# A perceiver layer on one core: cross attention's outputs stay on chip, and the output projection moves into the last batch

## The chip, the cores and the metric

The kernel runs on one core of a Trainium2 chip. The metric is the time of one execution on the device in microseconds (us), median of several runs; lower is better.

## The reference, cut to what matters

x is 8 batches of 64 tokens of width 512 (512 tokens, four token tiles of 128). One layer is cross attention over 1601 context tokens with 16 heads, then self attention with relative distances, then a low-rank attention with a mixture of experts. The change touches only the seam of the first two:

```python
def _L0_xattn_ref(Q, K, V, mask, ...):
    ...
    out = jnp.einsum('bhqk,bhkd->bhqd', attn, v)
    out = out.transpose(0, 2, 1, 3).reshape(Q.shape[0], -1, D_MODEL)
    return out @ WO_w.T + WO_b
...
x = x + _L0_xattn_ref(_layernorm(x), ctx_1024, ctx_1024, mask, ...)
x = x + _L0_attn_ref(_layernorm(x), ...)
```

So the attention outputs are multiplied with WO, WO's bias and x are added (this sum is x1), and x1 is normed token by token before the projections of self attention.

## The kernel before, in words

The program is a chain of stages; each is a block in which every engine has its own list of instructions, and semaphores order them. A block ends when all engines are through.

Cross attention works on batches (64 tokens) and on head pairs. A batch has eight iterations p = 0 to 7, one for each pair. Lists of steps written out by `batch_steps` and `iteration` give all engines the same order:

- S (scores): TensorE multiplies the pair's queries with the keys (L720), and ScalarE reads the result out of PSUM (L518).
- M: VectorE masks and takes the maximum (L619). E: ScalarE's exponential (L526). H: ScalarE's fp16 high half (L534). L: VectorE's low half (L586).
- SP turns each half with a DMA transposition (L440, `turn`), the high half of pair p in iteration p and the low half in iteration p + 1.
- PV: TensorE multiplies the turned halves with the values, first the high half (L736), then the low half (L741). It is the last step of the next iteration. O and D: ScalarE (L544) and VectorE (L647) scale and write the pair's output, two pieces of 64x32, an iteration later again.
- K and V jobs: TensorE projects keys and values (L693) into a ring of three PSUM banks, ScalarE writes the high half (L504, L508), VectorE the low half (L586). In each batch these jobs are spread over the iterations, for the next batch too; the last batch has none after iteration 5.

D writes into `out_b`, a tile for two batches of 64 tokens. SP stores a batch to memory (`scratch_attn`) in iteration 1 of the next one (L445), the last one at the end (L488), and context loads (L108) for the next batch follow in iterations 0 to 3.

`project_stage` loads the outputs back with woT, x and the bias, then the three weights w2q, w2k, w2v and the embeddings (L895 to L902), all in SP's one queue; POOL loads the other rows. TensorE turns the outputs (L816, sixteen transposes), ScalarE copies them with WV's bias (L992), TensorE makes four products, one for each token tile (L823), VectorE adds them to x plus bias (L1023, L1027) and takes statistics (L787), then `Norm` gives h. h is turned (L816), copied (L1035) and multiplied with w2q; ScalarE takes the products out (L1000), after a cast of the embeddings (L996), and then the keys'. The tiles `p_x` and `p_attnT` later serve as staging for the distances.

## Time and profile before

| | |
|---|---|
| runs | 1351.71, 1345.51, 1341.52 us; median 1345.51 |
| the profiled execution | 1354.01 us, its span 1352.1 us |
| mean granted clock of TensorE | 0.935 |
| TensorE | 1182.3 us busy, 87% |
| VectorE | 927.6 us, 69% |
| ScalarE | 848.0 us, 63% |
| moved by DMA | 216.81 MB, 160 GB/s |
| cross attention | from 26 to 783 us; batch 6 ends at about 703, the last one at 783 |
| the projection until h is normed | 783 to 819 us |

Busy shares are means over stages with different limits. TensorE's 87% holds for cross attention and the experts; between 783 and 819 us it works 21.6 us of 37, at a mean clock of 0.68. What a change in a stage is worth is read from which wait ends last there. The clock is given as a share of full speed, 1.00 for 2.4 GHz and 0.50 for 1.2 GHz.

### The profile page before, as it was taken

What the parts mean: (1) busy time and instruction counts of PE and PEld (TensorE: products, weight loads), DVE (VectorE), ACT (ScalarE), POOL (GpSimd) and SP (SyncE); (2) the same over time, 40 slices, a digit from 0 to 9 for tenths busy, and PEclk for the clock granted to TensorE, in tenths of its full rate; (3) what the DMA queues carried; (4) which work ended last, traced back from release to release, by engine and by line L of the source; (5) the groups of instructions that cost most, each with busy time, mean ns of one, the idle gap of its engine ahead of it and who ended that gap; (6) DMA issues with size and microseconds to landing.
All of it is one profiled execution on the core that took longest, in us unless ns stands there. A gap on an engine that the chain in (4) does not pass through costs nothing. (4 is left out here: it accounts for less than half of the span.)

```text
span 1352.1 us, 25048 instructions
## 1 busy us (share of the span) xinstructions
PE 1182.3 (87%) x10506; PEld 747.0 (55%) x10506; DVE 927.6 (69%) x1475; ACT 848.0 (63%) x999; POOL 73.9 (5%) x41
## 2 busy tenths in 40 slices
PE   5899999999999999999999458877556799999995
PEld 3445555554555555545555334644254778888883
DVE  5346767776777676777776615576477889999982
ACT  3447767677677676776777614712054578888872
POOL 0000000000000000000000000030021011112210
PEclk9999999999999999999999768888686799999998
DMA  5525675575466655765664670350152699999972
GB/s 209 157 63 115 114 151 119 108 164 113 99 147 116 149 119 100 165 120 102 146 118 81 115 255 0 104 116 0 40 187 110 216 352 369 370 362 365 363 272 47
DMA packets 305248, 216.81 MB, mean 160 GB/s; under 512 B 237664, under 2 KB 263904, under 8 KB 304736
## 3 DMA queue, kind: packets, MB, share of 16 engines
q1 hardware_dynamic: 302832, 209.97, 57.9%
q0 software_dynamic: 2304, 5.24, 2.0%
q8 instruction: 83, 1.36, 0.4%
q14 instruction: 29, 0.24, 0.1%
HBM read 147.81 MB, written 13.63 MB: 119 GB/s over the span
## 5 line engine op out<-in xcount | busy, mean ns | idle before, releaser
L693 PE MATMUL x_ring<-wv_s,ctx_s 128*128 128x512 f16 (+1 forms) x1248 | 285.1, 385 | 18.6 <-DVE qT L586 18.0
L693 PE MATMUL x_ring<-ctx_s,wk_s 128*128 128x402 f16 x1536 | 271.0, 333 | 3.5 <-DVE ctx_s L124 2.5
L1657 DVE SCALAR_TENSOR_TENSOR e_w<-e_raw,e_w 128x2048 f16<-128x2048 f32 x90 | 204.2, 2286 | 28.2 <-ACT e_w L1653 28.2
L693 PEld LDWEIGHTS x_ring<-wv_s,ctx_s 128*128 128x128 f16 (+1 forms) x1248 | 121.8, 100 | 169.9 <-DVE qT L586 20.8
L693 PEld LDWEIGHTS x_ring<-ctx_s,wk_s 128*128 128x128 f16 x1536 | 146.6, 98 | 124.4 <-issue 13.1
L1653 ACT ACTIVATE e_w<-e_raw 128x2048 f16<-128x2048 f32 x90 | 169.5, 1902 | 0.0
L1865 PE MATMUL e_ps<-e_outT,e_w 128*128 128x128 f16 x2880 | 165.6, 220 | 2.6 <-DVE e_w L1657 1.4
L1865 PEld LDWEIGHTS e_ps<-e_outT,e_w 128*128 128x128 f16 x2880 | 163.5, 99 | 3.3 <-DVE e_w L1657 1.6
L586 DVE SCALAR_TENSOR_TENSOR x_v<-x_ring,x_v 128x512 f16<-128x512 f32 (+1 forms) x104 | 70.6, 690 | 92.6 <-ACT x_v L508 91.9
L586 DVE SCALAR_TENSOR_TENSOR x_prob_s<-x_prob,x_prob_s 128x1601 f16<-128x1601 f32 x64 | 116.8, 1824 | 17.1 <-ACT x_prob_s L534 17.1
L508 ACT ACTIVATE x_v<-x_ring 128x512 f16<-128x512 f32 (+1 forms) x104 | 61.9, 595 | 105.1 <-PE x_ring L693 105.1
L526 ACT ACTIVATE x_prob<-x_prob,x_negmax 128x1601 f32<-128x1601 f32 x64 | 104.0, 1626 | 36.4 <-DVE x_negmax L623 36.3
L619 DVE CUSTOM_DVE_ANT_0 x_prob<-x_prob,x_mask 128x1601 f32<-128x1601 f32 x64 | 117.0, 1828 | 0.0
L518 ACT ACTIVATE x_prob<-x_ps_s,x_shift 128x1608 f32<-128x1608 f32 x64 | 102.5, 1602 | 20.0 <-PE x_ps_s L720 19.2
L534 ACT ACTIVATE x_prob_s<-x_prob 128x1601 f16<-128x1601 f32 x64 | 98.2, 1534 | 0.2
L124 DVE TENSOR_TENSOR ctx_s<-ctx_raw,ctx_s 128x1608 f16<-128x1608 f32 x32 | 58.7, 1834 | 47.5 <-ACT ctx_s L116 47.5
L1865 PE MATMUL e_ps<-e_w,e_gT 128*128 128x512 f16 x360 | 83.3, 389 | 7.1 <-issue 3.8
L720 PE MATMUL x_ps_s<-x_kT_late,x_q_s 64*128 64x402 f16 x384 | 77.7, 335 | 0.0
L736 PE MATMUL x_ps_o<-x_v,x_probT 128*128 128x128 f16 (+1 forms) x832 | 59.9, 225 | 18.0 <-DVE x_out_b L647 13.6
L736 PEld LDWEIGHTS x_ps_o<-x_v,x_probT 128*128 128x128 f16 (+1 forms) x832 | 53.9, 101 | 33.6 <-DVE x_out_b L647 17.9
L1865 PEld LDWEIGHTS e_ps<-e_w,e_gT 128*128 128x128 f16 x360 | 34.9, 100 | 49.5 <-issue 9.4
L586 DVE SCALAR_TENSOR_TENSOR x_kT_late<-x_ring,bias_k,x_kT_late 128x402 f16<-128x402 f32 x64 | 39.9, 633 | 32.0 <-ACT x_kT_late L504 31.4
(256 smaller groups left out, 1414.6 us busy)
## 6 DMA issues: line engine op xcount, KB each, us to landing
e_raw<-in_w SPq DMA_DIRECT2D x90, 1024.0 KB, 7.5
ctx_raw<-in_ctxT SPq DMA_DIRECT2D x32, 804.0 KB, 5.5
x_mask_raw<-in_mask SPq DMA_DIRECT2D x16, 400.2 KB, 6.1
scratch_qT<-qT SPq DMA_DIRECT2D x4, 512.0 KB, 7.7
x_probT<-x_prob_s SPq DMA_TRANSPOSE x128, 3.9
scratch_q_rel<-p_x SPq DMA_DIRECT2D x8, 256.0 KB, 3.9
scratch_q_rel<-p_attnT SPq DMA_DIRECT2D x8, 256.0 KB, 4.6
q_rel<-scratch_q_rel SPq DMA_DIRECT2D x4, 512.0 KB, 6.9
```

The lines of the kernel that those rows point to most:

```text
L508: nc.scalar.activation(v[0:n, half, 0, kt, :], bank[0:n, :], ACT.Copy, scale=V_SCALE / W_SCALE).then_inc(job_hi, 1)
L518: nc.scalar.activation(prob[:, k, :].rearrange("p (c n) -> p c n", n=KC), ps_s[:, :, 0:KC], ACT.Identity, bias=shift[:]).then_inc(scores_r ...
L526: nc.scalar.activation(prob[:, k, 0:KEYS], prob[:, k, 0:KEYS], ACT.Exp, bias=negmax[:, k:k + 1], scale=SCALE / W_SCALE, accum_out=total[:, ...
L534: nc.scalar.activation(prob_s[:, k, 0, 0:KEYS], prob[:, k, 0:KEYS], ACT.Copy, scale=P_SCALE).then_inc(p_hi, 1)
L586: return nc.vector.scalar_tensor_tensor(out=out, in0=psum, scalar=scale, in1=hi, op0=op, op1=ALU.subtract)
L619: nc.vector.tensor_tensor_reduce(out=prob[:, k, 0:KEYS], in0=prob[:, k, 0:KEYS], in1=mask01[:], scale=1.0, scalar=LOWEST, op0=ALU.mult, op ...
L693: last = nc.tensor.matmul(out, a(i), b(j), start=(start and n == 0), stop=(stop and n == 2))
L720: last = nc.tensor.matmul(ps_s[:, j, 0:KC], q_s[row:row + S, i, 2 * p:2 * p + 2, :].rearrange("p h s -> p (h s)"), keys_at(c, k, j)[row:ro ...
L736: nc.tensor.matmul(ps_o[:, k * 128:(k + 1) * 128], probT[0:m, k, 0, kt, :], v[0:m, a.half(p), :, kt, cols], start=(kt == 0), stop=False)
L1653: self.nc.scalar.activation(self.part(n, 0), self.raw[:, n % RAW], ACT.Copy, scale=W_SCALE).then_inc(self.w_hi, 1)
L1657: self.nc.vector.scalar_tensor_tensor(out=self.part(n, 1), in0=self.raw[:, n % RAW], scalar=W_SCALE, in1=self.part(n, 0), op0=ALU.mult, op ...
L1865: last = nc.tensor.matmul(to, a(i), b(j), start=(start and n == 0), stop=(stop and n == 2))
```

## The change

The attention output stays in a tile on the chip, `attn`, which is the later `x2`; batch b is written to partitions 0 to 63 or 64 to 127 of token tile b // 2. All stores and the load of it go, with the two semaphores that guarded `out_b`. In the last batch the context's raw tiles are free, so attnT, woT and the bias lie there. SP loads x (into x1) and the bias after the high half's transposition of p = 0, and woT after that of p = 1. New steps: X0 (VectorE adds the bias to x) at the end of iteration 5; A t (turn token tile t, ScalarE copies it in four pieces) and X t (product, addition, statistics): A0, A1, X0 in iteration 6, A2, X1, X2 in iteration 7, A3 and X3 at the end, when the last batch pair is complete. The old step A (masks) is called B. The next stage starts with the norm; its three weights get a semaphore each, and its staging gets a tile of its own. x1, x2 and the norm's tiles are allocated first, so that later tiles lie at other addresses.

```diff
-    return (read + [("S", p)] + low + [("M", p)] + added + list(jobs[:1]) + list(early) + list(jobs[1:2]) + [("E", p)]
+    return (read + [("S", p)] + low + [("M", p)] + added + list(turn) + list(jobs[:1]) + list(early) + list(jobs[1:2]) + [("E", p)]
...
-        out += iteration(5, keys_of(3, 3))
-        return out + iteration(6, []) + iteration(7, []) + [("O", NP - 2), ("D", NP - 2), ("L", NP - 1), ("PV", NP - 1), ("O", NP - 1), ("D", NP - 1)]
+        out += iteration(5, keys_of(3, 3), late=[("X0",)])
+        out += iteration(6, [], turn=[("A", 0), ("A", 1), ("X", 0)]) + iteration(7, [], turn=[("A", 2), ("X", 1), ("X", 2)])
+        return out + [("O", NP - 2), ("D", NP - 2), ("L", NP - 1), ("PV", NP - 1), ("O", NP - 1), ("D", NP - 1), ("A", 3), ("X", 3)]
...
-        out_b = sb("out_b", [S, 2, D])
+        attn, x1, norm = keep["x2"], keep["x1"], keep["norm"]
+        spare = keep["ctx_raw"][:].rearrange("p i k n -> p (i k n)")
+        attnT = spare[:, 0:NK * T].rearrange("p (k t) -> p k t", t=T)
+        wo = spare[:, NK * T:NK * T + NK * D].rearrange("p (k n) -> p k n", n=D)
+        bo = spare[:, NK * T + NK * D:NK * T + (NK + 1) * D]
...
-                        if p == 1 and not a.first:
-                            store(a)
+                        if p < 2 and not a.more:
+                            if p == 0:
+                                for j in range(NC):
+                                    sp.wait_ge(ctx_ready[j], B)
+                                sp.dma_start(x1[:], io["x"].rearrange("(t p) d -> p t d", p=P)).then_inc(x_in, 16)
+                                sp.dma_start(bo, io["bias_row"][R_BO].partition_broadcast(P)).then_inc(x_in, 16)
+                            else:
+                                sp.dma_start(wo, io["woT"].rearrange("(k p) n -> p k n", p=P)).then_inc(wo_in, 16)
...
+                        elif s[0] == "A":
+                            t = s[1]
+                            act.wait_ge(aT_ps, t + 1)
+                            for k in range(NK):
+                                last = nc.scalar.activation(attnT[:, k, t * P:(t + 1) * P], ring[:, t % 2, k * P:(k + 1) * P], ACT.Identity,
+                                                            bias=keep["bias"][:, BV + k:BV + k + 1])
+                            last.then_inc(aT_ready, 1)
...
-                            out=out_b[:, a.half(p), col:col + DH], in0=ps_o[rows, at:at + DH],
+                            out=attn[to, b // 2, col:col + DH], in0=ps_o[rows, at:at + DH],
...
+                        elif s[0] == "X0":
+                            dve.wait_ge(x_in, 32)
+                            nc.vector.tensor_tensor(x1[:], x1[:], bo.unsqueeze(1).broadcast_to([P, NT, D]), ALU.add).then_inc(with_bias, 1)
+                        elif s[0] == "X":
+                            t = s[1]
+                            dve.wait_ge(with_bias, 1)
+                            dve.wait_ge(x1_ps, t + 1)
+                            nc.vector.tensor_tensor(x1[:, t, :], x1[:, t, :], ring[:, 2, :], ALU.add).then_inc(x1_done, 1)
+                            dve.wait_ge(x1_done, t + 1)
+                            norm.tile_stats(nc, chain, x1, t)
...
+                def turn_outputs(a, t):
+
+                    pe.wait_ge(o_read, 4 * NP * (t + 1))
+                    if t < 2:
+                        pe.wait_ge(job_lo, a.before(len(a.jobs)))
+                    else:
+                        pe.wait_ge(aT_ready, t - 1)
+                    for k in range(NK):
+                        last = nc.tensor.transpose(ring[:, t % 2, k * P:(k + 1) * P], attn[:, t, k * P:(k + 1) * P],
+                                                   const[:, C_IDENT:C_IDENT + P])
+                    last.then_inc(aT_ps, 1)
+
+                def project(a, t):
+                    pe.wait_ge(wo_in, 16)
+                    pe.wait_ge(aT_ready, t + 1)
+                    if t:
+                        pe.wait_ge(x1_done, t)
+                    else:
+                        pe.wait_ge(job_lo, a.before(len(a.jobs)))
+                    for k in range(NK):
+                        last = nc.tensor.matmul(ring[:, 2, :], attnT[:, k, t * P:(t + 1) * P], wo[:, k, :],
+                                                start=(k == 0), stop=(k == NK - 1))
+                    last.then_inc(x1_ps, 1)
...
-                sp.dma_start(attn[:], io["attn"].rearrange("(t two) s d -> (two s) t d", two=2)).then_inc(attn_in, 16)
-                sp.dma_start(wo[:], io["woT"].rearrange("(k p) n -> p k n", p=P)).then_inc(wo_in, 16)
-                sp.dma_start(x[:], io["x"].rearrange("(t p) d -> p t d", p=P)).then_inc(x_in, 16)
-                sp.dma_start(rows[:, R_BO], io["bias_row"][R_BO].partition_broadcast(P)).then_inc(x_in, 16)
...
-                pe.wait_ge(weights_in, 48)
+                pe.wait_ge(weights_in[0], 16)
```

Where the order of work moves, two places matter. The first is TensorE's list in iteration 7 of the last batch, from the last scores of pair 7 to the end of cross attention (`x_ps_o` is the PSUM tile of PV, `x_ring` the ring of banks, `x` the kept outputs, `ctx_raw` the tile that now holds attnT and woT). Before:

```order
L720 MATMUL x_ps_s<-x_kT_late,x_q_s 128x402
L736 MATMUL x_ps_o<-x_v,x_probT 128x128 [waits x_turned_hi0,x_o_read]
L736 MATMUL x_ps_o<-x_v,x_probT 128x128 x12
L741 MATMUL x_ps_o<-x_v,x_probT 128x64 [waits x_turned_lo0]
L741 MATMUL x_ps_o<-x_v,x_probT 128x64 x12
```

In the changed kernel:

```order
L743 MATMUL x_ps_s<-x_kT_late,x_q_s 128x402
L756 MATMUL x_ring<-const,x 128x128 [waits x_aT_ready,x_o_read]
L756 MATMUL x_ring<-const,x 128x128 x3
L768 MATMUL x_ring<-ctx_raw 128x512 [waits x_x1_done,x_aT_ready,x_wo_in]
L768 MATMUL x_ring<-ctx_raw 128x512 x3
L768 MATMUL x_ring<-ctx_raw 128x512 [waits x_x1_done,x_aT_ready,x_wo_in]
L768 MATMUL x_ring<-ctx_raw 128x512 x3
L783 MATMUL x_ps_o<-x_v,x_probT 128x128 [waits x_turned_hi0,x_o_read]
L783 MATMUL x_ps_o<-x_v,x_probT 128x128 x12
```

The turning of a tile and two products, the second with a wait for VectorE, now stand between the scores and PV of the pair before.

The second is SP's queue in iterations 0 and 1 of the last batch: the high half's transposition of p = 0, and what follows. Before:

```order
L440 DMA_TRANSPOSE x_probT<-x_prob_s 128x13x128 [waits x_o_done,x_p_hi]
L440 DMA_TRANSPOSE x_probT<-x_prob_s 128x13x128 [waits x_p_lo]
L440 DMA_TRANSPOSE x_probT<-x_prob_s 128x13x128 [waits x_o_done,x_p_hi]
L445 DMA scratch_attn<-x_out_b 64x512 [waits x_o_read]
L440 DMA_TRANSPOSE x_probT<-x_prob_s 128x13x128 [waits x_p_lo]
```

In the changed kernel:

```order
L449 DMA_TRANSPOSE x_probT<-x_prob_s 128x13x128 [waits x_o_done,x_p_hi]
L475 DMA x<-in_x 128x4x512 [waits ctx_ready2,ctx_ready3,ctx_ready1,ctx_ready0]
L476 DMA ctx_raw<-in_bias_row 128x512
L449 DMA_TRANSPOSE x_probT<-x_prob_s 128x13x128 [waits x_p_lo]
L449 DMA_TRANSPOSE x_probT<-x_prob_s 128x13x128 [waits x_o_done,x_p_hi]
L478 DMA ctx_raw<-in_woT 128x4x512
L449 DMA_TRANSPOSE x_probT<-x_prob_s 128x13x128 [waits x_p_lo]
```

Two loads now stand ahead of the low half's transposition of p = 0, and woT's load ahead of that of p = 1, where a store of a batch's output stood.

## Rows read from the trace of the kernel before

**Rows 1.** Timeline, all engines (start, duration, engine, line, tiles, wait before), 782 to 805 us

```profile
782.46 0.53 DVE L647 SCALAR_TENSOR_TENSOR x_out_b<-x_ps_o,x_rtotal,x_out_low 64x32 f32<-64x32 f32 x2 [5.15 <-ACT x_out_low L544]
...
785.69 0.41 SPq L895 DMA_DIRECT2D p_attn<-scratch_attn  x1
...
791.43 3.68 PE L816 MATMUL p_ps<-const,p_attn 128*128 128x128 f32 x16 [9.64 <-DMA p_attn<-scratch_attn]
792.59 0.69 ACT L992 ACTIVATE p_attnT<-p_ps,bias 128x512 f32<-128x512 f32 x1 [10.16 <-PE p_ps L816]
...
795.85 1.28 ACT L810 ACT_TABLE_LOAD   x1
797.52 17.07 PE L823 MATMUL p_ps<-k_rel,p_attnT 128*128 128x512 f32 x32 [2.41 <-DMA k_rel<-in_woT]
...
804.39 0.69 DVE L1027 TENSOR_TENSOR x<-x,p_ps 128x512 f32<-128x512 f32 x1 [1.23 <-PE p_ps L823]
```

**Rows 2.** Timeline, all engines, 800 to 830 us

```profile
800.04 0.55 SPq L902 DMA_DIRECT2D p_emb<-in_emb_fwd  x1
800.87 2.29 DVE L1023 TENSOR_TENSOR x<-p_x,rows 128x2048 f32<-128x2048 f32 x1 [17.89 <-DMA rows<-in_bias_row]
...
815.34 0.69 DVE L787 BATCH_NORM_STATS2 p_norm_stats<-x 128x6 f32<-128x512 f32 x1
...
817.14 1.91 DVE L1031 TENSOR_SCALAR h<-x,p_norm_mom,p_norm_rstd 128x512 f32<-128x512 f32 x4
...
829.33 0.69 ACT L1000 ACTIVATE q_rel<-p_ps,bias 128x512 f16<-128x512 f32 x1 [12.04 <-PE p_ps L823]
```

**Rows 3.** Timeline, TensorE and SP's queue, in batches 1, 6 and 7

```profile
196.55 0.55 PE L741 MATMUL x_ps_o<-x_v,x_probT 128*128 128x64 f16 x13 [0.54 <-DMA x_probT<-x_prob_s]
...
638.30 0.98 SPq L445 DMA_DIRECT2D scratch_attn<-x_out_b  x1
...
639.97 7.73 SPq L440 DMA_TRANSPOSE x_probT<-x_prob_s  x2
...
646.56 0.55 PE L741 MATMUL x_ps_o<-x_v,x_probT 128*128 128x64 f16 x13 [0.69 <-DMA x_probT<-x_prob_s]
...
727.46 1.04 SPq L445 DMA_DIRECT2D scratch_attn<-x_out_b  x1
...
732.69 0.56 PE L741 MATMUL x_ps_o<-x_v,x_probT 128*128 128x64 f16 x13 [1.04 <-DMA x_probT<-x_prob_s]
```

**Rows 4.** Timeline, all engines, end of batch 6 and iterations 5 to 7 of the last

```profile
696.50 1.69 ACT L500 ACTIVATE x_q_s<-x_q_raw,const 128x256 f16<-128x256 f32 x4
...
757.67 1.83 DVE L586 SCALAR_TENSOR_TENSOR x_prob_s<-x_prob,x_prob_s 128x1601 f16<-128x1601 f32 x1 [2.25 <-ACT x_prob_s L534]
...
758.96 1.60 ACT L518 ACTIVATE x_prob<-x_ps_s,x_shift 128x1608 f32<-128x1608 f32 x1 [0.84 <-PE x_ps_s L720]
...
763.25 1.57 PE L736 MATMUL x_ps_o<-x_v,x_probT 128*128 128x128 f16 x13 [4.34 <-DVE x_out_b L647]
...
767.02 1.60 ACT L518 ACTIVATE x_prob<-x_ps_s,x_shift 128x1608 f32<-128x1608 f32 x1 [0.46 <-PE x_ps_s L720]
```

**Rows 5.** DMA issues, 700 to 850 us (count, KB each, median us from issue to landing)

```profile
x_probT<-x_prob_s SPq DMA_TRANSPOSE x18, 4.0
...
p_emb<-in_emb_fwd SPq DMA_DIRECT2D x1, 128.0 KB, 9.5
```

**Rows 6.** Windows: busy time of each engine, TensorE's granted clock, DMA share, GB/s

```profile
758.00:760.00 2.00, 0.91 (x6) 0.15 (x2) 1.72 (x3) 1.16 (x2) 0.00 (x0) 0.66 0.63 118
...
764.00:766.00 2.00, 2.00 (x25) 1.63 (x25) 0.00 (x0) 1.97 (x4) 0.00 (x0) 0.50 0.00 0
...
776.00:778.00 2.00, 0.00 (x0) 0.00 (x0) 1.27 (x3) 0.00 (x0) 0.00 (x0) 0.50 0.81 148
...
802.00:804.00 2.00, 2.00 (x4) 0.85 (x3) 1.16 (x1) 0.00 (x0) 0.00 (x0) 0.57 1.04 385
```

**Rows 7.** The page's costliest groups, the experts' weights on VectorE

```profile
L1657 DVE SCALAR_TENSOR_TENSOR e_w<-e_raw,e_w 128x2048 f16<-128x2048 f32 x90 | 204.2, 2286 | 28.2 <-ACT e_w L1653 28.2
```

More of the change, by code:

```diff
@@ L234, with iteration @@
 B_ALL = 28
-def iteration(p, jobs, early=(), middle=(), late=(), start=False):
+def iteration(p, jobs, early=(), middle=(), late=(), turn=(), start=False):
     read = [("O", p - 2)] if p >= 2 or not start else []
@@ L474, in body @@
                             load_context(sp, io, keep, b + 1, NC - 1, 0)
-                        if p == 4 and not a.first:
-                            sp.wait_ge(out_stored, 16 * b)
-                            sp.sem_inc(out_free, 1)
                         if p == 5 and a.more:
@@ L844, in sem @@
             return ctx.enter_context(nc.semaphore("p_" + name))
-        x, attn = sb("x", [P, NT, D]), sb("attn", [P, NT, D])
-        attnT, hT, w2v = sb("attnT", [P, NK, T]), sb("hT", [P, NK, T]), sb("w2v", [P, NK, D])
-        wo, w2k = (keep["k_rel"][:, n * B * NP // 2:(n + 1) * B * NP // 2, :].rearrange(
-            "p i s -> p (i s)").rearrange("p (k n) -> p k n", n=D) for n in range(2))
+        hT, w2v, staging = sb("hT", [P, NK, T]), sb("w2v", [P, NK, D]), sb("staging", [P, 8, D])
+        w2k = keep["k_rel"][:, B * NP // 2:, :].rearrange("p i s -> p (i s)").rearrange("p (k n) -> p k n", n=D)
         w2q = keep["q_rel"][:, 0:B * NP // 2, :].rearrange("p i s -> p (i s)").rearrange("p (k n) -> p k n", n=D)
@@ L857, in stage @@
         def stage(slot):
-            return (x, attnT)[slot // 4][:, slot % 4, :]
-        v = attn
-        norm = Norm(nc, ctx, "p_norm")
+            return staging[:, slot, :]
+        v, norm = keep["x2"], keep["norm"]
         ps = ctx.enter_context(nc.psum_tensor("p_ps", [P, 8, 512], F32))
@@ L867, in project_stage @@
         ident = const[:, C_IDENT:C_IDENT + P]
-        attn_in, x_in, rows_in, wo_in, weights_in = map(sem, ("attn_in", "x_in", "rows_in", "wo_in", "weights_in"))
-        dve_done, aT_ps, aT_ready, x1_ps, h_ready = map(sem, ("dve_done", "aT_psum", "aT_ready", "x1_psum", "h_ready"))
+        rows_in = sem("rows_in")
+        weights_in = [sem(f"weights_in{n}") for n in range(3)]
+        dve_done, h_ready = map(sem, ("dve_done", "h_ready"))
         hT_ps, hT_ready, k_ps, q_ps, v_ps, hi_ready = map(
@@ L932, in _ @@
                                lambda k: hT[:, k, :], NK).then_inc(q_ps, 1)
+                pe.wait_ge(weights_in[1], 16)
                 for c in range(NK):
@@ L989, in _ @@
             def _(act):
-                for k in range(NK):
-                    act.wait_ge(aT_ps, k + 1)
-                    nc.scalar.activation(attnT[:, k, :], ps[:, k, :], ACT.Identity,
-                                         bias=bias[:, BV + k:BV + k + 1]).then_inc(aT_ready, 1)
                 norm.scalar(nc, act)
@@ L1021, in _ @@
                 chain = Chain(dve, dve_done)
-                dve.wait_ge(x_in, 32)
-                chain.link(nc.vector.tensor_tensor(
-                    x1[:], x[:], rows[:, R_BO, :].unsqueeze(1).broadcast_to([P, NT, D]), ALU.add))
-                for t in range(NT):
-                    dve.wait_ge(x1_ps, t + 1)
-                    chain.link(nc.vector.tensor_tensor(x1[:, t, :], x1[:, t, :], ps[:, 4 + t, :], ALU.add))
-                    norm.tile_stats(nc, chain, x1, t)
                 norm.vector(nc, dve, chain, x1, 1e-5, stats=False)
@@ L2084, in build @@
         keep["spent"] = []
+        keep["x2"], keep["x1"] = sb("x2", [P, NT, D]), sb("x1", [P, NT, D])
+        keep["f"], keep["norm"] = keep["x1"], Norm(nc, ctx, "p_norm")
         with ExitStack() as first:
@@ L2116, in build @@
             self_attention(nc, io, keep)
-        keep["f"], keep["out"] = sb("f", [P, NT, D]), sb("c_out", [P, NT, L])
+        keep["out"] = sb("c_out", [P, NT, L])
         keep["up"], keep["router"] = sb("up", [P, NL, D]), sb("router", [P, NK, E])
```

45 lines of the change are left out of this document (18 added, 27 removed).

## The prediction

> **What bounds the kernel now.** I read the timeline at the end of cross attention first, then the stage behind it, then what each engine waits for in the last batch, and last the granted clock there. Cross attention ends with VectorE's last output rows, 782.46 + 0.53 = 782.99 us [rows 1]; I call this moment D. From there nothing overlaps: the output goes to memory and comes back (the next stage's first load is issued at 785.69), TensorE starts to turn it at 791.43, waits until 797.52 for its weights, and hands the first product to VectorE only at 804.39, since it runs at the low clock. The last statistics end at 815.34 + 0.69 = 816.03, the normed rows at 817.14 + 1.91 = 819.05, and ScalarE takes the first product of self attention at 829.33 [rows 2]. This is 46.34 us behind D, and from there ScalarE paces the stage. The reader is to see one chain in which each step starts when the one before ends.
>
> In batches 0 to 6 TensorE sets the pace. Once in each of batches 1 to 6 the second PV group waits for its turned low half [rows 3]. In the last batch TensorE has little left: from iteration 5 on it waits for VectorE, 4.34 us ahead of a PV group [rows 4], so an iteration's length is the loop scores, ScalarE's read, VectorE's maximum and output, PV, next scores. Work put into that loop is free only as far as it fits the waits.
>
> **1. The stores go.** In batches 1 to 6 SP issues the store of the batch before at p = 1, then a context load, then the transposition of the low half. In batch 6 the store stands at 638.30 and the transposition at 639.97, and PV waits 0.69 us for the landing [rows 3]. The six waits are 0.54 (the first shown), 0.80, 0.47, 0.46, 0.65 and 0.69, 3.6 us together. The store's issue takes 0.98 us or more, which is longer than each wait, so without it all six should vanish: **-3.6 us**. The ends are 0 (something else ends each wait) and -3.6. VectorE writes the same two 64x32 pieces as before, now to the other half of the partitions in odd batches; costed at nothing, since it lies in VectorE's idle time while TensorE has jobs.
>
> **2. Loads in the last batch.** x and the bias (1280 KB) are issued at p = 0, woT (1024 KB) at p = 1 in place of the last store, each ahead of a low half's transposition in the one queue of SP. A transposition lands in 4.0 us at the median [rows 5], but behind store and context load it took from 639.97 until 646.56, 6.6 us [rows 3]. With woT issued where the store was (727.46) and the transposition at about 728.5, it lands near 735.3, while the PV group ran at 732.69: **+2.6 us**, and the loop has no slack to take it back. Ends 0 (it lands as before) and +3.4 (8.2 us from the first load's issue, as in batch 6, and 0.2 for the added bytes). For x at p = 0 I take nothing: a context load alone stands at that place in batches 1 to 6, and none of the six waits is there. The Trainium skill says in DMA: Bandwidth & Descriptors, queues, rings and completion order, that on each SDMA engine descriptors are consumed in ring order; this speaks against the change's place for woT: by it the sum below stands, without it (the landing as before) it would be 2.6 lower, -17.1. The 6.6 us behind a load against 4.0 alone agree with it.
>
> **3. The bias addition** (X0) is one 128x2048 addition, 2.29 us [rows 2], ahead of a low half that VectorE waits for 2.25 us [rows 4]: **+0.1**.
>
> **4. Iterations 6 and 7.** The scores of pair 6 are done when ScalarE reads them at 758.96, until 760.56 [rows 4]. Meanwhile TensorE turns tiles 0 and 1, four transposes each at 3.68/16 = 0.23 us [rows 1], free. ScalarE then copies tile 0 in four pieces of 128x128. The trace has none of that size; one of 128x256 takes 1.69/4 = 0.42 [rows 4], one of 128x512 0.69 [rows 1], and the line through them gives 0.29. I take 0.34 each, 1.4 for four, to 761.9. TensorE starts product 0 at 762.1. A product of four fp32 matmuls costs 6.87 at the low clock (797.52 to 804.39) and (17.07 - 6.87)/3 = 3.4 at the high one [rows 1]. The clock there alternates in the rows: 0.66 at 758 to 760 and back at 0.50 by 764 to 766 [rows 6]. I take 5.1 us, to 767.2. PV of pair 5 stood at 763.25 and stands behind it now, pair 7's scores too. From PV to ScalarE's read was 3.77 us (767.02 less 763.25), mostly at the low clock; behind a busy TensorE I take 3.2. So the read comes at 770.4, **3.4 late**. The copies of tile 1 push the exponential by 0.4, which hides.
>
> Iteration 7: VectorE's outputs, whose end starts PV, come 4.3 us behind that read as in iteration 6 (763.25 less 758.96 [rows 4]), at 774.7. Product 1 runs beneath (770.9 to 774.5), free. Product 2 may overwrite the bank only after VectorE added product 1 (to 775.5); it ends at 779.0, PV of pair 6 at 780.4, its output is read and written by 781.6, the low half of pair 7 by 783.4, its transposition lands at 787.4, and with PV, read and output (0.9 + 0.6 + 0.5 and two hand-overs) D comes at 789.6: **+6.6 us** together. Queued behind product 2 are PV 6 on TensorE and, behind the statistics of tile 2, the last low half on VectorE, which starts all that is left. The ends are +5 (high clock throughout) and +17.4 (every product 6.87, the PV and score groups at the low clock, D at 800.4).
>
> The Trainium skill says in TensorE: Matmul & The Clock Gate, Part 4, that transposes in transpose mode don't count as busy for the clock gate; by it the turning ahead of product 0 wouldn't keep the clock up, product 0 would take 6.87 in place of 5.1, and the sum would be -12.7 in place of -14.5. The row of 16 transposes followed by a product that ran its first 6 us at 0.50 to 0.57 of the clock [rows 1, 6] agrees as far as it goes.
>
> **5. The tail.** From D: transposes and hand-over 1.16 (791.43 to 792.59 [rows 1]), copies 1.4, hand-over 0.2, product 3 at 6.1 (between 3.4 and 6.87, nearer to the low clock since TensorE sat idle), addition and statistics 1.4: the block ends at D + 10.3. Then two chains run. The norm: 3.0 as before (816.03 to 819.05), 0.2 for the block's turn and 0.7 since the table load of 1.28 us, hidden before behind the products, now stands in it; h at D + 14.2, and with the old 10.28 to ScalarE's first copy (819.05 to 829.33) D + 24.5. The loads: the three weights and the embeddings are issued only when the block starts. Before, 8.06 MB needed from 785.69 to 809.5 (emb_fwd, issued at 800.04, 9.5 to land [rows 2, 5]) at 385 GB/s [rows 6], which is 20.8 of transfer and 3.0 of latency. Now it is 4.65 MB with POOL's rows: 12.1 + 3.0 = 15.1, so the embeddings land at D + 25.4, and ScalarE's cast of them (0.5) stands ahead of its first copy: **D + 26.1** against 46.3, **-20.2 us**. The late one is now the embedding, no longer the norm. The first weight lands long before its use at D + 18.7.
>
> **Sum.** -3.6 + 2.6 + 0.1 + 6.6 - 20.2 = **-14.5 us**. Against the profiled execution's own 1354.0 this is 1339.5; that execution stands 8.5 above the median of the runs shown, 1345.5, so I predict **1331.0 us**. What lies behind the first copy is unchanged but for the separate staging tile, and keeps its time.
>
> **Rivals.** (a) *Forecast*, 1325 to 1337, chance 0.52. (b) *The low clock*: all four products at 6.87. D 17.4 late, the block 0.8 later than in the sum, -19.4 for the tail: -3.6 + 2.6 + 0.1 + 17.4 - 19.4 = -2.9, 1342.6. For it: 0.50 at 764 to 766 and again at 776 to 778 [rows 6]; against it: products are long busy stretches, and in the old stage the clock rose at the end of the first one (0.57 over its last 2 us, and 3.4 us for each of the next [rows 1, 6]). 0.14. (c) *The loads take the place of the wait removed*: weights and embeddings need the 23.8 us that they needed before, not 15.1. The tail then saves 11.5 and the sum is -5.8, 1339.7. Against it: fewer bytes. 0.13. (d) *Cheaper*: high clock throughout (D +5, product 3 at 3.4), woT costs 0.5: the tail saves 22.9, the sum is -20.9, 1324.6. 0.14. (e) *Slower*: x, x1 and the norm's small tiles now lie beneath everything, so every later tile has another address. If VectorE's cast of expert weights (L1657, 90 times 2.286 us [rows 7]) took over 0.16 us longer each, 14.5 us would be gone; at 0.3 it is 27 less 14.5, 12.5 slower, 1358. Nothing in the trace speaks for it but that nothing there can exclude it. 0.07. That the change doesn't do what it says would show in part 1 alone, 1334.6, inside the forecast's range.
>
> **Numbers.** 1% (about what a measurement of this kernel can tell from no change) is 13.5 us, so the border of faster is 1332.1, just above my number. Of the forecast 0.36 lie below it, with (d) 0.50. Within 1% are 0.16 of the forecast, (b), (c): 0.43. Slower is (e), 0.07. The range 1322 to 1343 holds (a) to (d) with the ends of the unknown prices, and leaves out (e) and some combinations.
>
> **What would show it.** Right: the second PV groups of p = 2 in batches 1 to 6 without idle time; in the last batch that group late by 2 to 3 us behind woT; the last output 9 us later (less what the stores gave); the product of tile 0 changing clock midway; and ScalarE's first copy of self attention waiting for the embeddings' load. Wrong: TensorE's clock at 0.50 through products 0 to 2; the first copy more than 30 us behind D; or another mean for the casts of expert weights.

## The result, and the profile after

Over 20 runs of each kernel the changed one takes 1341.03 us at the median (1337.40 to 1347.09), the kernel before 1349.34 (1341.52 to 1354.60). The ratio is **0.9941, 95% interval 0.9927 to 0.9955**: 8.0 us less (6.1 to 9.9), within 1%. I had said 14.5 less. (The difference of the two medians is 8.3.) The level also needs a word: the kernel before had a median of 1345.5 in the three runs shown, and of 1349.3 in twenty, so that 1331.0 was 3.8 too low before any term counted.

The profiled execution of the change took 1338.14 us, its span 1336.4. The page's first part, the row of the granted clock, and the experts' weight cast that answers to [rows 7]:

```profile
PE 1171.6 (88%) x10506; PEld 739.4 (55%) x10506; DVE 930.1 (70%) x1475; ACT 848.9 (64%) x1011; POOL 74.0 (6%) x41
...
PEclk9999999999999999999999879888777899999998
...
L1685 DVE SCALAR_TENSOR_TENSOR e_w<-e_raw,e_w 128x2048 f16<-128x2048 f32 x90 | 204.0, 2284 | 28.2 <-ACT e_w L1681 28.2
```

The two profiled executions differ by 15.7 us of span, close to my 14.5 and nearly twice what the medians say. It is therefore worth cutting this difference into stretches. The marks are the low PV group of batch 6's last pair (714.81 us before, 709.95 after; I call it the mark of the last batch), VectorE's last output (D), and ScalarE's first copy of self attention:

| us | before | after | difference |
|---|---|---|---|
| start to PV of batch 6's last pair | 714.8 | 710.0 | -4.9 |
| from there to D (the last batch) | 68.2 | 80.7 | +12.5 |
| D to the first copy | 46.3 | 26.8 | -19.5 |
| first copy to the end | 522.8 | 518.9 | -3.9 |

The outer two rows are not the change's work, as will be seen. The inner two are, and they come to -7.0; two executions stand behind this number, one of each kernel. The tail first; this is the timeline of the change, all engines (start, duration, engine, line, tiles, wait before), from the last PV to the first copy, and it answers to [rows 1, 2]:

```profile
790.15 0.53 DVE L660 SCALAR_TENSOR_TENSOR x<-x_ps_o,x_rtotal,x_out_low 64x32 f32<-64x32 f32 x2 [5.18 <-ACT x_out_low L548]
790.74 1.12 PE L756 MATMUL x_ring<-const,x 128*128 128x128 f32 x4 [1.25 <-DVE x L660]
791.90 1.14 ACT L580 ACTIVATE ctx_raw<-x_ring,bias 128x128 f32<-128x128 f32 x4 [1.78 <-PE x_ring L756]
793.14 6.20 PE L768 MATMUL x_ring<-ctx_raw 128*128 128x512 f32 x8 [1.28 <-issue]
...
801.14 0.38 SPq L945 DMA_DIRECT2D q_rel<-in_w2q  x1
801.15 1.28 ACT L861 ACT_TABLE_LOAD   x1 [8.12 <-PEq L428]
...
803.66 0.45 SPq L947 DMA_DIRECT2D p_emb<-in_emb_fwd  x1
804.87 3.67 PE L867 MATMUL p_ps<-const,h 128*128 128x128 f32 x16 [5.53 <-DVE h L1059]
...
817.09 0.51 ACT L1031 CAST emb_s<-p_emb 128x384 f16<-128x384 f32 x1 [14.43 <-DMA p_emb<-in_emb_fwd]
817.50 0.68 ACT L1035 ACTIVATE q_rel<-p_ps,bias 128x512 f16<-128x512 f32 x1
```

D is 790.15 + 0.53 = 790.68. The block ends 10.4 us later (801.1), one product of 6.20 us, mostly at the low clock, is the larger part of that, and ScalarE's table load now has nothing to hide behind. The longest wait is the last one: ScalarE's cast waits 14.43 us for the embeddings, which land 16 us after the next block starts. TensorE's product, which ScalarE copies right behind the cast, is not what it waits for.

### The profile page after: what moved, and what is told of

It is laid out like the page before. It is cut to its first block and busy times, and to the rows that moved or that the text cites. A ratio compares the mean times of both kernels' runs of the same rounds, so it can differ in the third digit from the quotient of the medians.

```text
span 1336.4 us, 25047 instructions
## 1 busy us (share of the span) xinstructions
PE 1171.6 (88%) x10506; PEld 739.4 (55%) x10506; DVE 930.1 (70%) x1475; ACT 848.9 (64%) x1011; POOL 74.0 (6%) x41
## 5 line engine op out<-in xcount | busy, mean ns | idle before, releaser
L1685 DVE SCALAR_TENSOR_TENSOR e_w<-e_raw,e_w 128x2048 f16<-128x2048 f32 x90 | 204.0, 2284 | 28.2 <-ACT e_w L1681 28.2
L522 ACT ACTIVATE x_prob<-x_ps_s,x_shift 128x1608 f32<-128x1608 f32 x64 | 102.4, 1601 | 19.4 <-PE x_ps_s L743 18.4
L783 PE MATMUL x_ps_o<-x_v,x_probT 128*128 128x128 f16 (+1 forms) x832 | 57.1, 219 | 5.8 <-DVE x L660 5.8
```

The costliest lines, as they stand in the source:

```text
L522: nc.scalar.activation(prob[:, k, :].rearrange("p (c n) -> p c n", n=KC), ps_s[:, :, 0:KC], ACT.Identity, bias=shift[:]).then_inc(scores_r ...
L783: nc.tensor.matmul(ps_o[:, k * 128:(k + 1) * 128], probT[0:m, k, 0, kt, :], v[0:m, a.half(p), :, kt, cols], start=(kt == 0), stop=False)
L1685: self.nc.vector.scalar_tensor_tensor(out=self.part(n, 1), in0=self.raw[:, n % RAW], scalar=W_SCALE, in1=self.part(n, 0), op0=ALU.mult, op ...
```

## The experiments

Each ratio is to runs of the kernel before that were taken beside the experiment (medians 1352.59 us for e1 to e4, 1350.32 for e5 to e8, 1348.56 for e8 again and e9), so ratios can be compared across experiments and times only within such a group.

**e1: woT early.** The load goes to iteration 6 of batch 6, when the last context tile has been read.

```diff
-                            else:
-                                sp.dma_start(wo, io["woT"]...).then_inc(wo_in, 16)
...
+                        if b == B - 2 and p == 6:
+                            for j in range(NC):
+                                sp.wait_ge(ctx_ready[j], B)
+                            sp.dma_start(wo, io["woT"]...).then_inc(wo_in, 16)
```

> The changed kernel with one move: woT is loaded in iteration 6 of batch 6 instead of iteration 1 of the last batch. Theory: in the last batch the second PV group of iteration 2 waited 5.66 us because the transposition of the low half stood behind woT's 1 MB in SP's queue, and the clock fell in that gap; together 6.8 us until the scores of pair 6. It expects that wait under 1 us, the last output (D) about 6 us earlier, at 784 to 785 us of the span, and 6 us less in all, ratio to the kernel before near 0.990. Rival: the pipeline of the last batch takes the wait back later, or the load only moves its price to batch 6: then D comes within 2 us of 790.7 and the ratio stays at 0.994.

Measured: 1335.10 us, ratio 0.9861 (0.9838 to 0.9883), and the last batch 72.6 us in place of 80.7; batch 6, where the load now stands, stays at 89.0. (D came at 788.8 all the same and not at 784 to 785: four of the six batches ahead of the mark were slow ones in this execution, as explained below at e4.) The load's place costs 8.1 us between these two traces, three times my 2.6. Of it 6.3 to 6.6 are there in every like pair of traces, and the last 1.7 comes and goes, as e6 shows. Timeline of the changed kernel, SP's queue and TensorE around the load:

```profile
722.62 0.99 SPq L478 DMA_DIRECT2D ctx_raw<-in_woT  x1
723.65 10.46 SPq L449 DMA_TRANSPOSE x_probT<-x_prob_s  x3
726.35 0.90 PE L783 MATMUL x_ps_o<-x_v,x_probT 128*128 128x128 f16 x13 [0.28 <-DVE x L660]
732.91 0.88 PE L788 MATMUL x_ps_o<-x_v,x_probT 128*128 128x64 f16 x13 [5.66 <-DMA x_probT<-x_prob_s]
735.84 4.70 PE L716 MATMUL x_ring<-ctx_s,wk_s 128*128 128x402 f16 x24
```

The same kernel in windows (busy time of each engine, granted clock, DMA share, GB/s):

```profile
726.00:728.00 2.00, 0.97 (x14) 0.73 (x13) 1.44 (x3) 1.89 (x2) 0.00 (x0) 1.00 0.96 303
728.00:732.00 4.00, 0.00 (x0) 0.00 (x0) 2.05 (x3) 1.85 (x3) 0.00 (x0) 0.75 1.26 177
732.00:734.00 2.00, 1.09 (x15) 0.85 (x17) 0.01 (x1) 0.18 (x1) 0.00 (x0) 0.50 1.00 210
```

The low half is issued at 723.65 and PV can start at 732.91, 9.3 us later; behind a store and an 804 KB load it was 6.6 [rows 3], alone 4.0 [rows 5]. TensorE idles 5.66 us and meanwhile its clock falls from 1.00 to 0.50, so PV takes 0.88 us where it took 0.56 [rows 3], and the scores and key jobs behind it are slow too. In e2 and e3, which leave woT in its place, the same group waits 5.62 and 5.44 us. In e1 it doesn't wait; this is its row:

```profile
733.34 0.54 PE L790 MATMUL x_ps_o<-x_v,x_probT 128*128 128x64 f16 x13
```

**e5: woT in the last batch, but behind the low half.** It tells whether the load hurts by being in flight, or by standing ahead.

```diff
                             turn(a, p - 1, 1)
+                        if p == 2 and not a.more:
+                            sp.dma_start(wo, io["woT"]...).then_inc(wo_in, 16)
                         turn(a, p, 0)
...
-                            else:
-                                sp.dma_start(wo, io["woT"]...).then_inc(wo_in, 16)
```

> The changed kernel with woT's load still in the last batch but issued behind the low half of pair 1, ahead of the high half of pair 2, about 1 us later than before. Theory (queue order): a transposition waits for what stands ahead of it in SP's queue, so the low half lands 4 us after its issue and the 5.7 us wait of the second PV group in iteration 2 is gone; the high half of pair 2 is issued 5 to 6 us later and is late by 0 to 3 us, so the last batch is 5 to 8 us shorter than in the changed kernel (80.6 us from the PV group of batch 6's last pair to the last output). Rival (contention): 1 MB beside transpositions slows whichever is in flight, wherever it stands; then a wait of 4 us or more stays at one of the PV groups of iterations 2 or 3, and the batch is within 2 us of 80.6.

Measured: 1332.60 us, 0.9869 (0.9836 to 0.9902), the last batch 71.7 us. Timeline of e5, with TensorE's group:

```profile
728.58 1.01 SPq L471 DMA_DIRECT2D ctx_raw<-in_woT  x1
...
731.00 0.56 PE L788 MATMUL x_ps_o<-x_v,x_probT 128*128 128x64 f16 x13 [0.16 <-DMA x_probT<-x_prob_s]
```

The group runs while the load is in flight and waits 0.16 us, and no other PV group up to 760 us waits for a transposition by more than that. So it is the place in the queue and not the load's being in flight. The trace agrees with the rule on ring order in the Trainium skill (DMA: Bandwidth & Descriptors, queues, rings and completion order), which I had weighed for this: 0.16 against 5.66 us.

**e2: embeddings behind the first weight**, ahead of the two that are needed later.

```diff
-                sp.dma_start(emb[:, 0:P], io["emb_rev"]).then_inc(emb_in, 16)
-                sp.dma_start(emb[:, P:], io["emb_fwd"]).then_inc(emb_in, 16)
+                    if n == 0:
+                        sp.dma_start(emb[:, 0:P], io["emb_rev"]).then_inc(emb_in, 16)
+                        sp.dma_start(emb[:, P:], io["emb_fwd"]).then_inc(emb_in, 16)
```

> The changed kernel with the embeddings' two loads issued right behind w2q, ahead of w2k and w2v. Theory: ScalarE's first copy of self attention's projections waited for the embeddings, which land 16.0 us after the block's start, and not for the product; it expects the cast without a wait for the load and the first copy at D + 23.5 to 24.5 in place of D + 26.8, so 2.5 to 3.5 us less in all. Rival: the product of w2q, late for other reasons, ends as late as the embeddings landed: then the first copy stays at D + 26 or more and nothing is gained; a second rival is that w2k now lands late and TensorE waits for it, which would give the gain back 14 us later.

Measured: 1339.40 us, 0.9908 (0.9889 to 0.9926). D to the first copy is 22.5 us in place of 26.8, 1 us below what I had expected. Timeline of e2, ScalarE:

```profile
809.75 0.51 ACT L1032 CAST emb_s<-p_emb 128x384 f16<-128x384 f32 x1 [4.39 <-DMA p_emb<-in_emb_fwd]
...
815.85 0.69 ACT L1036 ACTIVATE q_rel<-p_ps,bias 128x512 f16<-128x512 f32 x1 [5.58 <-PE p_ps L874]
```

The cast is now early and the copy waits for TensorE's product: the next thing late is the norm's chain, 4.3 us below the embeddings. The second rival is out: for the first 80 us behind the first copy ScalarE's work runs within 0.6 us of the change's, so w2k isn't late. Later the stretch does grow by 4 us, and with it falls the clock: from 220 to 280 us behind the first copy its mean is 0.85 here, 0.85 in e6 and 0.86 in the kernel before, against 0.92 in the change, e1 and e5.

**e3: the store put back, and e4: the store moved in the kernel before.** e3 is the changed kernel with a store of each batch's output at p = 1 of the next (batches 1 to 6) to a tensor that nobody reads. e4 is the kernel before with its store at p = 4 (and the guard behind it at p = 6).

```diff
 # e3, on the changed kernel
+                        if p == 1 and a.more and not a.first:
+                            sp.wait_ge(o_read, 2 * NP * b)
+                            sp.dma_start(io["attn"][b - 1, :, :], attn[...]).then_inc(out_stored, 16)
 # e4, on the kernel before
-                        if p == 1 and not a.first:
+                        if p == 4 and not a.first:
                             store(a)
```

> The changed kernel with one store put back in each of batches 1 to 6, at the place of the old one (p = 1, 128 KB from the kept output to a scratch tensor that nobody reads). Theory: the stores' issue ahead of the low half's transposition cost the waits of 0.46 to 0.80 us per batch, and their removal gave the 4.9 us by which the last batch began earlier. It expects these waits back, the last batch's first PV 4 to 5 us later than in the changed kernel (709.2 us) and a ratio near 0.9975. Rival: the 4.9 us are mostly another thing (addresses, chance of one execution): then the first PV comes at 709 to 711 and the ratio stays within 0.001 of 0.994.

> The kernel before with one move: the store of a finished batch is issued at p = 4 instead of p = 1 (its guard moves from p = 4 to p = 6). Theory: only the place of the store ahead of a low half that is needed soon cost time; it expects the six waits of batches 1 to 6 gone or under 0.3 us, the last batch 3.5 to 5 us earlier and a ratio of 0.9965 without any other part of the change. Rival: the store costs wherever it stands, since TensorE sets the pace and every low half is needed as soon: then waits appear in iteration 5 and the ratio is 0.999 to 1.000.

Measured: e3 1341.65 us, 0.9936 (0.9911 to 0.9960), the same as the change without the store; e4 1348.67 us, 0.9976 (0.9957 to 0.9995). In e3 the waits are back, 0.50 to 0.94 us in each of batches 1 to 6. First e3's row in batch 1, then TensorE's waits from 180 to 620 us in the change, then the same in e3 (total, times, longest):

```profile
195.83 0.56 PE L792 MATMUL x_ps_o<-x_v,x_probT 128*128 128x64 f16 x13 [0.50 <-DMA x_probT<-x_prob_s]
```

```profile
PE x_ring L716 <- DVE qT L597: 13.3, 5, 2.7
PE x_ring L716 <- DVE x_kT_late L597: 2.7, 5, 0.7
PE x_ps_o L788 <- DMA x_probT<-x_prob_s: 0.5, 3, 0.2
```

```profile
PE x_ring L720 <- DVE qT L601: 13.4, 5, 2.7
PE x_ps_o L792 <- DMA x_probT<-x_prob_s: 3.7, 6, 0.9
```

Without the store the waits for the transposition fall from 3.7 to 0.5 us, and 2.7 us of waits for a ring bank that VectorE frees have come instead, some 8 us later, among the jobs of iteration 3. My reading is that VectorE's order (low half, maximum, outputs, jobs) sets the batch, and that TensorE idles either ahead of PV or ahead of a job; e9 below moves that order. A batch is 89.0 to 89.3 us in both kernels where the clock doesn't fall, and this is the stronger evidence: the two ratios alone could only just tell 3.6 us from nothing. The last batch's mark does come 3.9 us later in e3 than in the change, close to the 4 to 5 that I had expected, but not for the reason that I gave: 1.5 lie ahead of batch 1, and the rest is one slow batch more.

Why e4 is 3 us below the kernel before (2.4 per thousand, 0.5 to 4.3) stays open; in its trace two of the six waits are still over 0.3 us (0.31 and 0.57), and one of batches 1 to 6 is slow where three are in the kernel before.

Nor do the waits always vanish where no store stands. In e1, e2, e6, e8 and e9 the low half of pair 1 in batch 2 lands 8.1 to 8.2 us after its issue and TensorE waits 1.55 to 1.74 us for it; in the other seven traces it runs 6.6 to 6.9 us after it. Batches 1 to 6 of e8 have 2.8 us of such waits without a store. Timeline of e1:

```profile
286.93 0.56 PE L790 MATMUL x_ps_o<-x_v,x_probT 128*128 128x64 f16 x13 [1.55 <-DMA x_probT<-x_prob_s]
```

In e1, e2, e6 and e8 this batch takes 89.9 to 90.1 us though its V job isn't slow. What decides between the two landings no run shows.

What differs more often from batch to batch is the clock. Rows of the change: two V jobs behind the same wait in two batches, and the two batches in windows (from PV of pair 7 to the next one's):

```profile
325.81 2.76 PE L716 MATMUL x_ring<-wv_s,ctx_s 128*128 128x512 f16 x12 [2.56 <-DVE qT L597]
...
415.05 4.45 PE L716 MATMUL x_ring<-wv_s,ctx_s 128*128 128x512 f16 x12 [2.70 <-DVE qT L597]
```

```profile
262.81:351.80 88.99, 85.78 (x655) 47.37 (x653) 63.47 (x110) 64.74 (x86) 0.00 (x0) 1.00 0.62 127
351.80:442.73 90.93, 87.43 (x656) 47.69 (x653) 64.03 (x110) 64.74 (x86) 0.00 (x0) 0.98 0.61 124
```

A batch with the slow job is 90.4 to 91.1 us long. The profiled execution of the kernel before had three such among batches 1 to 6, that of the change one, and those six batches took 539.0 and 536.4 us. This is 2.7 of the -4.9 us in the first table's first row; the other 2.2 lie ahead of batch 1, where no store stood in either kernel. The -3.9 of its last row go with the clock too, as said at e2.

**e6: e1 and e2 together.** The edits are those two.

> Both moves together: woT in batch 6, embeddings behind w2q. Theory: the two waits lie in different stages and add up, 8 us of the last batch and 4 us of the tail: the last batch 72 to 73 us, the first copy 22.5 us behind D, ratio to the kernel before 0.983 to 0.986. Rival: with D earlier something else becomes late in the tail, and the pair gives no more than woT alone, 0.986 to 0.988.

Measured: 1333.29 us, 0.9868 (0.9841 to 0.9896), not below e1 though the trace has 22.3 us from D to the first copy. Its last batch was 74.3 us against 72.6 in e1, and its stretch behind the first copy 523.2 against 518.3, by the same code. The 3.8 us less than e1 from D to the first copy (26.1 there) is thus seen in the trace and not in the medians. The 1.7 us of the last batch are product 0, which changes clock midway in e6 and not in e1. Its row in e6, then in e1:

```profile
761.14 5.37 PE L770 MATMUL x_ring<-ctx_raw 128*128 128x512 f32 x8 [1.75 <-issue]
```

```profile
763.51 3.67 PE L770 MATMUL x_ring<-ctx_raw 128*128 128x512 f32 x8 [1.63 <-issue]
```

With woT in its old place there are both as well: 5.37 us in the change and e2, 3.67 in e3, whose last batch is 79.2 us in place of 80.7. Like with like, woT's place costs 6.3 to 6.6 us: the change and e2 less e6, or e3 less e1.

**e7: nothing turned or multiplied before D**, on e6.

```diff
-        out += iteration(6, [], turn=[("A", 0), ("A", 1), ("X", 0)]) + iteration(7, [], turn=[("A", 2), ("X", 1), ("X", 2)])
-        return out + [..., ("D", NP - 1), ("A", 3), ("X", 3)]
+        out += iteration(6, []) + iteration(7, [])
+        return out + [..., ("D", NP - 1), ("A", 0), ("A", 1), ("X", 0), ("A", 2), ("X", 1), ("A", 3), ("X", 2), ("X", 3)]
```

> The same as the pair of moves, but all turning and all four products stand behind the last output; nothing is put into iterations 6 and 7. Theory: the insertion cost 4.4 us of the last batch (72.6 against 68.2 before the change) and saves three products in the tail; it expects the last batch at 68 to 69 us, the block's end 23 us behind D in place of 10.4, so 8 to 9 us more in all than the pair of moves (ratio 0.990 to 0.992). Rival: the insertion costs the last batch as much as it saves at the end; then the two kernels are within 2 us.

Measured: 1341.76 us, 0.9930 (0.9901 to 0.9959), 8.5 us over e6. The last batch is 69.3 us and D to the first copy 34.5. Timeline of e7, TensorE's first and last product behind D (781.03):

```profile
782.02 4.10 PE L771 MATMUL x_ring<-ctx_raw 128*128 128x512 f32 x8 [0.42 <-issue]
...
796.29 3.67 PE L771 MATMUL x_ring<-ctx_raw 128*128 128x512 f32 x8 [0.94 <-DVE x L706]
```

Against e6, three products more behind D cost 12.2 us, and taking them out of the iterations gave back 5.0: the insertion pays, though it isn't free.

**e8: the same work spread over the waits**, on e6: A0 in iteration 5, A1 and X0 in iteration 6, A2 and X1 in iteration 7, X2 between the last low half and its PV.

```diff
-        out += iteration(5, keys_of(3, 3), late=[("X0",)])
-        out += iteration(6, [], turn=[("A", 0), ("A", 1), ("X", 0)]) + iteration(7, [], turn=[("A", 2), ("X", 1), ("X", 2)])
-        return out + [..., ("L", NP - 1), ("PV", NP - 1), ...]
+        out += iteration(5, keys_of(3, 3), turn=[("A", 0)], late=[("X0",)])
+        out += iteration(6, [], turn=[("A", 1), ("X", 0)]) + iteration(7, [], turn=[("A", 2), ("X", 1)])
+        return out + [..., ("L", NP - 1), ("X", 2), ("PV", NP - 1), ...]
...
-                        pe.wait_ge(job_lo, a.before(len(a.jobs)))
+                        pe.wait_ge(job_lo, a.before(len(a.jobs) - (t == 0)))
```

The last two lines let tile 0's turning start one job earlier, since one job now stands behind it.

> The pair of moves with the products put where TensorE waits: tile 0 is turned in iteration 5, tile 1 and product 0 in iteration 6, tile 2 and product 1 in iteration 7, product 2 between VectorE's last low half and the last PV. Theory: the 4.4 us of insertion came from product 0 starting behind ScalarE's copies and from product 2 ahead of PV 6; a product started right behind the scores ends as VectorE's output does, so the last batch takes 69 to 70 us, 3 to 4 us less than the pair of moves alone, ratio 0.981 to 0.983. Rival: at the low clock a product takes 6.9 us and doesn't fit the 4.3 us gap; then the batch stays at 72 us or more.

Measured: **1325.31 us, 0.9820 (0.9792 to 0.9847)**, and run again 1327.24 us, 0.9830 (0.9802 to 0.9858). Timeline of e8, TensorE in iterations 6 and 7 and the tail:

```profile
759.18 3.60 PE L770 MATMUL x_ring<-ctx_raw 128*128 128x512 f32 x8
763.11 0.90 PE L785 MATMUL x_ps_o<-x_v,x_probT 128*128 128x128 f16 x13 [0.33 <-DVE x L662]
...
765.95 3.60 PE L770 MATMUL x_ring<-ctx_raw 128*128 128x512 f32 x8
771.10 0.90 PE L785 MATMUL x_ps_o<-x_v,x_probT 128*128 128x128 f16 x13 [1.55 <-DVE x L662]
...
772.52 3.68 PE L770 MATMUL x_ring<-ctx_raw 128*128 128x512 f32 x8
...
804.67 0.69 ACT L1038 ACTIVATE q_rel<-p_ps,bias 128x512 f16<-128x512 f32 x1 [5.33 <-PE p_ps L876]
```

Each product starts straight behind scores, transposes or PV, runs 3.60 to 3.68 us, and is over before what the next PV waits for has come. The last batch is 67.9 us, as before the change (68.2), and the tail 22.0 (67.4 and 22.8 in e8 again).

> The same kernel as e8_spread, run again beside e9_no_stall on one chip. A ratio of 0.982 +- 0.003 to the kernel before. In its trace the V job behind the 2.6 us wait for VectorE in iteration 6 takes 2.76 us in some batches and 4.0 to 4.5 in others, and a batch is 89.0 or 90 to 91 us long.

**e9: is it the wait that decides on the clock?** On e8, step C of context chunk 3 (VectorE's share of splitting the next batch's context) moves from ahead of the low half and the maximum to behind them, so that VectorE comes 1.83 us sooner to the read behind which TensorE's 2.6 us wait ends.

```diff
-    out += iteration(5, values_of(4, 5, 6, mark="'"), late=[("C", 3)])
-    out += iteration(6, keys_of(0, 0, 1, 2, mark="'") + values_of(7, mark="'"))
+    out += iteration(5, values_of(4, 5, 6, mark="'"))
+    out += iteration(6, keys_of(0, 0, 1, 2, mark="'") + values_of(7, mark="'"), early=[("C", 3)])
```

> e8_spread with step C of context chunk 3 (its split into halves for the next batch) moved from the end of iteration 5 to between the first two jobs of iteration 6, in all batches but the last. In the traces so far VectorE's 1.83 us of it stand ahead of the low half and the maximum, and TensorE waits 2.6 us once a batch for the ring bank that VectorE reads behind them; in that wait its clock falls in some batches and not in others. Theory (the wait sets whether the clock falls, and costs its own length): the wait shrinks to 0.8 us or less, the V job behind it takes 2.76 us in every batch, and a batch is 87.2 to 88.2 us in place of 89.0 or 90 to 91: 6 to 14 us less than e8_again, ratio to before 0.972 to 0.978, and a smaller spread of the runs. Rival (the wait moves: VectorE or the transpositions pace the batch): TensorE waits as long at another place, batches stay at 89.0 or more, ratio 0.982. Second rival (the clock falls by itself, wherever it is): 4.0 to 4.5 us jobs are still there without a wait ahead of them.

Measured: 1323.89 us, 0.9802 (0.9772 to 0.9833), which can't be told from e8 again beside it. The first rival holds in the main: the wait for the ring bank is gone, and one for the low half's transposition of the same iteration has come, in every batch, 1.8 to 3.6 us in batches 1 to 6. Two of its rows:

```profile
330.99 0.56 PE L790 MATMUL x_ps_o<-x_v,x_probT 128*128 128x64 f16 x13 [1.80 <-DMA x_probT<-x_prob_s]
```

```profile
510.99 0.88 PE L790 MATMUL x_ps_o<-x_v,x_probT 128*128 128x64 f16 x13 [3.61 <-DMA x_probT<-x_prob_s]
```

With its bank free earlier TensorE reaches the low PV group before the half has landed; in SP's queue the query load and two mask loads stand ahead of it. Four batches are 88.3 to 88.8 us, a little below the rival's 89.0, and two 90.9 and 92.6, in which the clock fell to 0.52 and 0.50 behind the two waits shown. In none of the twelve traces does the clock fall between 100 and 710 us without a wait of 1.8 us or more just ahead, so the second rival has nothing for it.

## Why the prediction was right or wrong

| term | predicted | measured | from |
|---|---|---|---|
| 1 stores go | -3.6 | about 0 | e3 against the change; batches 89.0 to 89.3 in both |
| 2 woT's load | +2.6 | +6.4 to +8.1 | last batch 80.7 against 74.3 in e6 and 72.6 in e1 |
| 3 bias addition | +0.1 | 0 | the row below |
| 4 iterations 6 and 7 | +6.6 | +6.1 to +4.4 | 74.3 and 72.6 against 68.2 before |
| 5 tail | -20.2 | -19.5 | 26.8 against 46.3 |
| sum | -14.5 | -7.0 | medians: -8.3 |

Terms 2 and 4 share 12.5 us; where the 1.7 us of product 0's clock are put decides on the split.

**Term 1 failed in its step "all six should vanish, -3.6".** In the trace of the change the waits did vanish but for 0.16 and 0.20 us, but their time was not TensorE's to gain. I had named 0 as one end (something else ends each wait) and chose the other, since the issue of the store was longer than each wait. That settles whether the wait goes, not whether the batch gets shorter. What I left out was what TensorE waits for next. A sign was in the trace of before: once a batch, in iteration 6, TensorE waits 2.4 to 2.6 us for a bank that VectorE frees, so that it runs ahead of VectorE there. That wait itself hardly grew (12.8 us for five of them before, 13.3 in the change, 13.4 in e3); the gained time went into five new waits of up to 0.7 us for a bank in iteration 3, which e3 doesn't have.

**Term 2 failed in its size, +2.6**, beyond the end of +3.4 that I had given it. Order and place were right: the low half of pair 1 is late behind woT. Two things were mis-sized. The landing took 9.3 us from the issue (9.2 in e2, 8.7 in e3) and not 6.8: I had taken the 6.6 us behind an 804 KB load and added 0.2 for the larger one. And I priced the wait at its own length. Of the 8.1 us between the last batch of the change and e1's, 6.4 were lost by the read of pair 6's scores (760.92 in the change, 51.0 behind its mark; 44.5 in e1). The late PV group itself is 5.1 of it (732.91, 23.0 behind the mark, against 732.69, 17.9 behind it, before); the rest comes in the iterations behind it, which ran partly at 0.50. The last 1.7 is product 0, 5.37 us against 3.67 in e1, which e6 has without the late group. Here the wait cost more than it lasted, and the clock fell in it.

I had put the load of x and the bias at nothing. It can cost 0.4 us: behind it the low half of pair 0 makes TensorE wait 0.53 us, and the next scores are read 0.4 later behind the mark than before (12.0 against 11.6); in e3, e5 and e8 neither is seen.

**Terms 3 and 4.** Timeline of the changed kernel in iterations 6 and 7, which answers to [rows 4]:

```profile
758.24 2.28 DVE L698 TENSOR_TENSOR x<-x,ctx_raw 128x2048 f32<-128x2048 f32 x1
...
760.46 1.83 DVE L597 SCALAR_TENSOR_TENSOR x_prob_s<-x_prob,x_prob_s 128x1601 f16<-128x1601 f32 x1
760.92 1.60 ACT L522 ACTIVATE x_prob<-x_ps_s,x_shift 128x1608 f32<-128x1608 f32 x1
...
763.65 5.37 PE L768 MATMUL x_ring<-ctx_raw 128*128 128x512 f32 x8 [2.50 <-issue]
...
768.86 0.89 PE L783 MATMUL x_ps_o<-x_v,x_probT 128*128 128x128 f16 x13
...
771.30 1.60 ACT L522 ACTIVATE x_prob<-x_ps_s,x_shift 128x1608 f32<-128x1608 f32 x1 [0.54 <-PE x_ps_s L743]
771.69 3.60 PE L768 MATMUL x_ring<-ctx_raw 128*128 128x512 f32 x8
...
776.88 3.67 PE L768 MATMUL x_ring<-ctx_raw 128*128 128x512 f32 x8 [1.60 <-DVE x L703]
...
780.39 0.89 PE L783 MATMUL x_ps_o<-x_v,x_probT 128*128 128x128 f16 x13
```

The bias addition ends as the low half may start (term 3). Product 0 took 5.37 us (5.1 said), and changed clock midway: 0.53 in 764 to 766 us and 1.00 in 768 to 770. Read to read is 10.4 us in place of 8.1, +2.3 where I said 3.4; read to D is 19.4 in place of 16.0, +3.4 where I said 3.2. The mechanism holds, PV 5 behind product 0 and PV 6 behind product 2. The 5.7 of this execution become 4.0 in e1, whose product 0 took 3.67 us, and stay 5.7 in e6, where it took 5.37 (the other 0.4 of term 4 lie ahead of iteration 6, where x's load stands). By my use of the rule on transposes in the Trainium skill (TensorE: Matmul & The Clock Gate, Part 4) product 0 would have taken 6.87 us; at 5.37 here and in e6, 3.67 in e1 and 3.60 in e8, with transposes ahead each time, the runs don't bear that use of it out.

**Term 5 was right**: the block ends at D + 10.4 (10.3 said), product 3 took 6.20 us (6.1 said), the embeddings landed 16 us after the block's start (15.1 said), and the cast waits for them. One step was mis-sized where it didn't count: the norm's chain, said to reach the first copy at D + 24.5, reaches it at D + 22.5 in e2.

**The rivals.** (b) is out: product 3 (6.20 us) ran mostly at the low clock, product 0 (5.37) in its first part, products 1 and 2 (3.60 and 3.67) not at all. (c) is out, 16 us and not 23.8. (d) is out: woT cost more and not less, and product 3 wasn't at the high clock. (e) is out: the cast of expert weights takes 2284 ns, 2286 before. That (c)'s sum, -5.8, is near the result is no support for it.

**What the profiled pair would have taught.** Its -15.7 us looks like my -14.5 confirmed, and would have been luck: the table of stretches shows that -4.9 and -3.9 of it lie where the change does nothing that counts. Over all twelve traces the stretch behind the first copy lasted from 518.3 to 523.2 us.

## What to carry to other kernels

A wait that a change removes is worth its time only if the engine then waits for nothing else in the same batch of work; look for its next wait before you count the first. A large load costs by its place in the queue: put it behind the small transfer that someone waits for (here 6 to 8 us for one line), and count the clock that falls in the wait beside the wait itself. Work for an engine with idle stretches was nearly free here when each piece went into a stretch that is longer than the piece, one in each (e8 with the loads moved, 21 to 25 us below the kernel before where the change as it was gave 8).

## What the runs showed of the hardware

- TensorE's clock may fall, or not, in one and the same wait. In the eleven traces that have it (all but e9) the V job behind the wait of 2.2 to 2.7 us took 2.76 us 49 times and 4.0 to 4.5 us 28 times of 77, at the same lengths of the wait. A batch with a slow one is 1.4 to 2.1 us longer. An estimate from these numbers: with seven such places an execution can gain or lose 10 to 15 us, the size of the 13 us between the fastest and the slowest run of the kernel before; how many slow jobs those two runs had wasn't traced.
- A DMA transposition on the chip of 128x1664 fp16 is done 4.0 us after its issue at the median. Behind an 804 KB load in the same queue TensorE could start 6.3 to 7.0 us after its issue, with a store ahead of both or without, and in batch 2 of five traces 8.1 to 8.2; behind a 1024 KB load 8.7 to 9.3 (three traces).
- A product of a token tile (four fp32 matmuls, eight rows of the trace, 128x512) takes 3.60 us at full clock and 6.20 to 6.87 with the clock at or near half. Product 0 took 5.37 us in three traces and 3.67 in three, behind waits of 1.75 to 2.50 and of 1.25 to 1.63 us.
